# Lookups before the even tile's transposes, another split of gathered features, and the last two tiles' products in four parts

**Profiler page.** One profiled execution on the slowest core, in us unless ns is written; L12 is line 12 of the kernel. 1 busy time (PEld: TensorE's weight loads), 2 busy tenths in 40 slices (PEclk: granted clock), 3 DMA queues, 4 the chain that ended last, 5 costly groups with the idle time before them and its releaser, 6 DMA issues.

```text
span 367.7 us, 13609 instructions
## 1 busy us (share of the span) xinstructions
PE 348.2 (95%) x6162; PEld 313.7 (85%) x6162; DVE 244.8 (67%) x315; ACT 154.0 (42%) x294; POOL 261.0 (71%) x274
## 2 busy tenths in 40 slices
PE   4899989899997999999999999999999999998977
PEld 1787988799997998989999998999999998996866
DVE  4787896789094991879448992879448992763130
ACT  4387625352434433363344534364344534331412
POOL 6888777777777777777777777777777777777200
PEclk9999999999998999999999999999999999999989
DMA  8995475244243242334233442334233432222100
GB/s 200 269 249 128 101 187 154 60 109 103 52 99 99 80 110 52 89 80 111 74 82 83 114 104 61 82 87 110 68 86 84 110 83 59 54 52 60 26 4 1
DMA packets 17465, 35.08 MB, mean 95 GB/s; under 512 B 5794, under 2 KB 6955, under 8 KB 17408
## 3 DMA queue, kind: packets, MB, share of 16 engines
q0 software_dynamic: 8448, 17.32, 19.3%
q1 hardware_dynamic: 8416, 16.63, 17.8%
q10 hardware_dynamic: 544, 0.27, 0.3%
HBM read 34.19 MB, written 0.01 MB: 93 GB/s over the span
## 4 chain that ended last, share of the span: by engine, by line
PE 79%; POOL 8%; issue 5%; DMA 2%; DVE 2%; ACT 2%; SPq 0%; ACTq 0%
PE look L340 22%; PE look L342 19%; PE prod L362 12%; PE mlp L375 9%; POOL rows L291 8%; PE look L320 6%; PE mlp L381 6%; PE look L375 2%; DMA emb<-in_tbl 2%; DVE table_lo L668 2%; PE mlp L370 1%; PE mlp L417 1%; DMA rows<-in_tbl,index 1%; ACT emb L557 1%; ACT table_hi L522 1%
## 5 line engine op out<-in xcount | busy, mean ns | idle before, releaser
L291 POOL DMA_INDIRECT rows<-in_tbl,index x264 | 260.0, 985 | 81.4 <-issue 79.2
L681 DVE TENSOR_SCALAR hot<-shifted 125x1056 fp32r<-125x1056 f32 (+3 forms) x180 | 192.8, 1113 | 78.0 <-PE look L342 71.1
L340 PE MATMUL look<-hot,table_hi 125*128 125x256 f32 x680 | 175.9, 297 | 4.5 <-DVE table_lo L668 4.0
L342 PE MATMUL look<-hot,table_lo 125*128 125x256 f32 x680 | 168.1, 285 | 0.0
L340 PEld LDWEIGHTS look<-hot,table_hi 125*128 125x128 f32 x680 | 131.0, 193 | 13.6 <-DVE table_lo L668 7.5
L342 PEld LDWEIGHTS look<-hot,table_lo 125*128 125x128 f32 x680 | 131.5, 193 | 0.2
L548 ACT ACTIVATE shifted<-id_rows,shifts 125x512 f32<-125x512 int32 (+1 forms) x76 | 49.8, 708 | 50.0 <-DVE hot L681 36.5
L557 ACT COPY emb<-look 128x256 f32<-128x256 f32 (+1 forms) x88 | 33.0, 462 | 81.0 <-PE look L342 62.3
L362 PE MATMUL prod<-emb 128*26 128x26 f32 x4096 | 53.2, 191 | 5.7 <-issue 4.9
L362 PEld LDWEIGHTS prod<-emb 128*26 128x26 f32 x4096 | 43.7, 103 | 17.0 <-issue 5.7
L528 ACT COPY emb<-look 128x512 f32<-128x512 f32 (+1 forms) x72 | 39.8, 660 | 5.9 <-PE look L320 5.9
(11 more groups left out here) (51 smaller groups left out, 98.4 us busy)
## 6 DMA issues: line engine op xcount, KB each, us to landing
id_rows<-in_ids_t SPq DMA_DIRECT2D x35, 256.0 KB
rows<-in_tbl,index POOLq DMA_INDIRECT x264
emb<-in_tbl SPq DMA_DIRECT2D x5, 448.0 KB
byj<-in_tbl SPq DMA_DIRECT2D x2, 448.0 KB
w_sb<-in_tbl SPq DMA_DIRECT2D x2, 448.0 KB
emb<-in_tbl SPq DMA_DIRECT2D x1, 560.0 KB
w_sb<-in_w SPq DMA_DIRECT2D x2, 256.0 KB
w_sb<-in_w SPq DMA_DIRECT2D x1, 512.0 KB
```

Source lines behind the costliest of these rows:

```text
L291: nc.gpsimd.indirect_dma_start(out=rows[r][:, i * DIM:(i + 1) * DIM], out_offset=None, in_=tables[order[first + i]], in_offset=bass.Indire ...
L340: nc.tensor.matmul(half, table_hi[k + i][0:ROWS_P, c, :], seen, start=(c == 0 and i == 0), stop=False, skip_group_check=True)
L342: last = nc.tensor.matmul(half, table_lo[k + i][0:ROWS_P, c, :], seen, start=False, stop=(c == CHUNKS[k] - 1), skip_group_check=True)
L681: nc.vector.tensor_scalar(hot[x % HOTS][0:ROWS_P, 0:pieces * PIECE].rearrange("p (a b) -> p a b", b=PIECE), shifted[use % 2][0:ROWS_P, 0:p ...
```

**Old kernel.**

| what | value |
| --- | --- |
| median of 3 runs (lowest to highest) | 367.72 us (366.27 to 370.32) |
| profiled execution: its own time, its span | 369.5 us, 367.7 us |
| mean granted TensorE clock in it | 0.991 |
| busy: PE, PEld | 348.2 us (95%), 313.7 us (85%) |
| busy: POOL, DVE, ACT | 261.0 us (71%), 244.8 us (67%), 154.0 us (42%) |

**Task.**

```python
e = jnp.stack([tbl_0[ids[:, 0]], ..., tbl_26[ids[:, 26]]], axis=1)   # 2048 x 27 x 128
dot = jnp.einsum('bnd,bmd->bnm', e, e)
z = dot.reshape(2048, 27 * 27)[:, idx]          # idx: the 351 pairs i < j
h = jnp.concatenate([z, dense_ctx], axis=1)     # 2048 x 367
h = jnp.maximum(h @ W_top1 + b_top1, 0.0)       # 367 x 512
h = jnp.maximum(h @ W_top2 + b_top2, 0.0)       # 512 x 256
y = h @ W_top3                                  # 256 x 1
```

**Change tried.**

`GATHER_ALL` names macros 2, 4 and 6 instead of 1, 3, 5 and 7, so five macros instead of four look the single feature up, and 262 gathers are issued instead of 264. In every macro but the first, group 4 is looked up ahead of the even tile's transposes instead of behind them, on TensorE and, for the copies, on ScalarE. The products of the last two tiles are no longer taken in one stretch, but in four parts, one behind each of the four column blocks of a layer 1. In the tail, the first tile's layer 1 is in one piece, its block-wise layer 2 and the banks are arranged anew, and some waits are for parts of a copy.

```diff
@@ -10,7 +10,7 @@
 MACRO = 2 * P
 N_ONE_HOT = 11
 
-GATHER_ALL = (1, 3, 5, 7)
+GATHER_ALL = (2, 4, 6)
 GROUP = 4
 
 PIECE = 32
@@ -115,9 +115,10 @@
 
     bank_uses = [("look", 0, g) for g in range(EARLY)]
     for m in range(MACROS):
+        bank_uses += [("look", m, 4)] * (m > 0)
         for h in range(2):
             bank_uses += [("turn", 2 * m + h, g) for g in range(len(row_groups(2 * m + h)))]
-            after = [(m, 4), (m, 5), (m + 1, 0), (m + 1, 1)] if h == 0 else [(m + 1, 2), (m + 1, 3)]
+            after = [(m, 4)] * (m == 0) + [(m, 5), (m + 1, 0), (m + 1, 1)] if h == 0 else [(m + 1, 2), (m + 1, 3)]
             bank_uses += [("look", *x) for x in after if x in look_no]
     use_of = {u: i for i, u in enumerate(bank_uses)}
 
@@ -170,8 +171,8 @@
 
 
         last_turned = [look[use_of["turn", TILES - 1, g] % BANKS] for g in range(TG)]
-        tail_banks = [[mlp[1], last_turned[1], mlp[0], mlp[1]],
-                      [last_turned[2], last_turned[3], last_turned[0], last_turned[2]]]
+        tail_banks = [[mlp[1], last_turned[1], mlp[0], mlp[0], mlp[1]],
+                      [last_turned[2], last_turned[3], last_turned[0], last_turned[1], last_turned[2]]]
 
         zeroed = sem("zeroed")
         consts_made = sem("consts_made")
@@ -396,7 +397,8 @@
                     last = turn_chunk(2, h, mlp[1], h * P)
                 last.then_inc(turned_full, 1)
 
-            def layer1(u):
+            def layer1(u, t=None):
+
                 pe.wait_ge(turned_read, u * 2 + 2)
                 pe.wait_ge(dense_in, u * 16 + 16)
                 if u == 0:
@@ -405,6 +407,8 @@
                     last = layer1_units(mlp[n // 2], (n % 2) * MACRO, n, 0, MACRO)
                     if n % 2 == 1:
                         last.then_inc(l1_full, 1)
+                    if t is not None:
+                        products(t, n * QUADS // N1, (n + 1) * QUADS // N1)
 
             def layer2(u):
                 pe.wait_ge(l1_read, u * 2 + 2)
@@ -425,33 +429,36 @@
                     last = turn_chunk(c, h, tail_banks[h][0], c * P)
                 last.then_inc(turned_full, 1)
 
-            def layer1_tail(h, first=0, last=N1):
-                if first == 0:
-                    pe.wait_ge(turned_read, LAST * 2 + h + 1)
-                    if h == 0:
-                        pe.wait_ge(dense_in, LAST * 16 + 16)
-                        pe.wait_ge(look_read, use_of["turn", TILES - 1, 1] + 1)
-                for n in range(first, last):
-                    done = layer1_units(tail_banks[h][1], n * P, n, h * P, (h + 1) * P)
-                if last == N1:
-                    done.then_inc(l1_full, 1)
-
-            def layer2_tail(h, first=0, last=N2):
-                if first == 0:
+            def layer1_tail(h, t=None):
+                pe.wait_ge(turned_read, LAST * 2 + 2 * h + 1)
+                if h == 0:
+                    pe.wait_ge(dense_in, LAST * 16 + 16)
+                    pe.wait_ge(look_read, use_of["turn", TILES - 1, 1] + 1)
+                for n in range(N1):
+                    for c in range(KC):
+                        if (n, c) == (0, KC - 1):
+                            pe.wait_ge(turned_read, LAST * 2 + 2 * h + 2)
+                        k = P if c < KC - 1 else K_LAST
+                        last = nc.tensor.matmul(tail_banks[h][1][:, n * P:(n + 1) * P], w1_sb[0:k, c, n * P:(n + 1) * P],
+                                                feats_t[0:k, c, h * P:(h + 1) * P], start=(c == 0), stop=(c == KC - 1))
+                    if n == N1 - 1:
+                        last.then_inc(l1_full, 1)
+                    if t is not None:
+                        products(t, n * QUADS // N1, (n + 1) * QUADS // N1)
+
+            def layer2_tail(h, n):
+                if n == 0:
                     pe.wait_ge(l1_read, LAST * 2 + h + 1)
                     if h == 0:
                         pe.wait_ge(l2_read, LAST)
-                for n in range(first, last):
-                    done = layer2_units(tail_banks[h][2], n * P, n, h * P, (h + 1) * P)
-                if last == N2:
-                    done.then_inc(l2_full, 1)
+                layer2_units(tail_banks[h][2 + n], n * P, n, h * P, (h + 1) * P).then_inc(l2_full, 1)
 
             def layer3_tail(h):
                 pe.wait_ge(l2_read, LAST + h + 1)
                 if h == 0:
                     pe.wait_ge(l3_read, LAST)
                 for c in range(N2):
-                    last = nc.tensor.matmul(tail_banks[h][3][0:1, 0:P], w3_sb[:, c:c + 1], h2[:, c, h * P:(h + 1) * P],
+                    last = nc.tensor.matmul(tail_banks[h][4][0:1, 0:P], w3_sb[:, c:c + 1], h2[:, c, h * P:(h + 1) * P],
                                             start=(c == 0), stop=(c == N2 - 1))
                 last.then_inc(l3_full, 1)
 
@@ -460,10 +467,13 @@
             THEN_QUADS = (16, 16, 24, 24, 32)
 
             def macro(m):
-                turn_rows(2 * m)
                 if m == LAST:
                     layer3(m - 2)
-                look_up(m, 4)
+                if m > 0:
+                    look_up(m, 4)
+                turn_rows(2 * m)
+                if m == 0:
+                    look_up(m, 4)
                 if (m, 5) in look_no:
                     look_up(m, 5)
                 if 1 < m < LAST:
@@ -474,13 +484,9 @@
                     turn_feats(m - 1)
                 if m < LAST:
                     look_up(m + 1, 1, 2 * m, THEN_QUADS)
-                if m == LAST:
-                    products(2 * m, 0, QUADS)
-                if m > 0:
-                    layer1(m - 1)
+                if m > 0:
+                    layer1(m - 1, 2 * m if m == LAST else None)
                 turn_rows(2 * m + 1, 0, None if m < LAST else TG - 1)
-                if m == LAST:
-                    turn_tail(0)
                 if m > 0:
                     layer2(m - 1)
                 if m < LAST:
@@ -495,17 +501,16 @@
                 spread_ids(g + 2)
             for m in range(MACROS):
                 macro(m)
-            turn_rows(TILES - 1, TG - 1, TG)
-            layer1_tail(0, 0, 2)
-            turn_rows(TILES - 1, TG)
+            turn_tail(0)
+            turn_rows(TILES - 1, TG - 1)
+            layer1_tail(0, TILES - 1)
+            layer2_tail(0, 0)
             layer3(LAST - 1)
-            products(TILES - 1, 0, QUADS)
-            layer1_tail(0, 2)
             turn_tail(1)
-            layer2_tail(0, 0, 1)
             layer1_tail(1)
             layer2_tail(0, 1)
-            layer2_tail(1)
+            layer2_tail(1, 0)
+            layer2_tail(1, 1)
             layer3_tail(0)
             layer3_tail(1)
 
@@ -584,22 +589,23 @@
 
             def relu2_tail(h):
                 act.wait_ge(h2_weighed, LAST)
-                act.wait_ge(l2_full, LAST + h + 1)
                 for n in range(N2):
-                    done = nc.scalar.activation(h2[:, n, h * P:(h + 1) * P], tail_banks[h][2][:, n * P:(n + 1) * P],
+                    act.wait_ge(l2_full, LAST + 2 * h + (n + 1 if h == 1 else N2))
+                    done = nc.scalar.activation(h2[:, n, h * P:(h + 1) * P], tail_banks[h][2 + n][:, n * P:(n + 1) * P],
                                                 ACT.Relu, bias=b2_sb[:, n:n + 1])
                 done.then_inc(l2_read, 1)
 
             def macro(m):
-                copy_turned(2 * m, 0, 3)
                 if m == 0:
+                    copy_turned(0, 0, 3)
                     round_table(NO - 1)
+                    copy_turned(0, 3)
+                    shift_ids(1, 0)
+                    copy_looked_up(0, 4)
                 else:
                     shift_ids(m + 1, 0)
-                copy_turned(2 * m, 3)
-                if m == 0:
-                    shift_ids(m + 1, 0)
-                copy_looked_up(m, 4)
+                    copy_looked_up(m, 4)
+                    copy_turned(2 * m)
                 shift_ids(m + 1, 1)
                 if (m, 5) in look_no:
                     copy_looked_up(m, 5)
@@ -692,7 +698,7 @@
                 dve.wait_ge(turned_full, LAST * 2 + h + 1)
                 bank = tail_banks[h][0]
                 nc.vector.tensor_copy(feats_t[:, 0:2, h * P:(h + 1) * P],
-                                      bank[:, 0:2 * P].rearrange("p (c b) -> p c b", c=2))
+                                      bank[:, 0:2 * P].rearrange("p (c b) -> p c b", c=2)).then_inc(turned_read, 1)
                 nc.vector.tensor_copy(feats_t[0:K_PAIRS, 2, h * P:(h + 1) * P],
                                       bank[0:K_PAIRS, 2 * P:3 * P]).then_inc(turned_read, 1)
 
@@ -748,7 +754,7 @@
                 dve.wait_ge(l3_full, LAST + h + 1)
                 if h == 0:
                     dve.wait_ge(y_out, LAST * 16)
-                nc.vector.tensor_copy(y_row[0:1, h * P:(h + 1) * P], tail_banks[h][3][0:1, 0:P]).then_inc(l3_read, 1)
+                nc.vector.tensor_copy(y_row[0:1, h * P:(h + 1) * P], tail_banks[h][4][0:1, 0:P]).then_inc(l3_read, 1)
 
```

(2 more changed lines are left out.)

**Estimate beforehand.** The prediction took TensorE to bound the kernel and summed 2.4 - 0.3 - 3.7 - 4.2 - 1.3 + 1.0 + 1.2 = -4.9 us, or 362.8 us, with a range of 358.5 to 367.0 us.

**After the run.** Run time went down by 1.5%.

| kernel | median us (lowest to highest, runs) | ratio to the kernel before, 95% interval |
| --- | --- | --- |
| before | 368.14 (366.27 to 370.32, 4) | |
| changed | 363.05 (362.77 to 363.49, 4) | 0.9846 (0.9802 to 0.9890) |

The changed kernel takes 5.1 us less. The forecast was 362.8 us. Four of the runs of the kernel before that were taken beside the experiments took over 1.5% longer than its fastest and are left out of every comparison. In the profiled execution the span is 361.0 us instead of 367.7, at a mean granted clock of 1.000 instead of 0.991. These are lines of the changed kernel's page: busy tenths in 40 slices, then groups of instructions by line.

What follows compares the result with a forecast made beforehand.

Steps and rivals of the forecast that it cites:

- 2.4 us for the lookup added to macro 7: Macro 7 now looks the single feature up, a net 20 matmuls on TensorE: about +2.4 us.
- 0.3 us for transposes: On TensorE, the two transposes that go were worth 0.3 us: -0.3 us.
- the first: Opening step, whole kernel: TensorE, busy 95% of the span, bounds it; GpSimd is done some 24 us before the end.
- The 3.7 us at macro 2: Macro 2: TensorE's 2.17 us wait for gathered rows and 1.5 us of half-clock lookups behind it go: -3.7 us.
- The terms for the clock: 1.5 us for half-clock lookups at macro 2 and 1.3 us for slow matmuls behind the products' last stall, both saved.
- 1.3 us behind the last stall: Twelve matmuls behind the undivided products' last stall took 2.74 us, about twice their full-clock need: -1.3 us.
- 5.5 us gross: Last two tiles' products in parts: -3.6 us of issue stalls, -0.6 us of slower matmuls around them, -1.3 us behind the last.
- the lost cover: Tail: products end later against layer 1, so less work covers VectorE's turning, packing and copying: +1.2 us.
- That products in parts run without stalls: Products in parts, as all other tiles have them, run without the undivided products' issue stalls of 1.45 and 2.12 us: -3.6 us.
- The 1.0 us for ScalarE's copies in a row: ScalarE copies the lookup before the transposed rows while the next lookup waits for a bank, in three macros: +1.0 us.
- The other side named in the forecast: ScalarE's copies delay seven macros, the row wait moves, lost cover eats the stalls' gain: about 370 us; slower by over 1%: 0.08.

**Why the time was right although several terms were not.**

The main cause of the gain is the order: with group 4 looked up ahead of the even tile's transposes, TensorE no longer waits for gathered rows. With the order alone the kernel took 365.59 us, against 368.73 for the kernel before in the same comparison; with everything but the order it took 368.24 us, against 368.20, so without it the rest brings nothing. How much the order brings depends on the split, the choice of macros that gather the seventeenth feature. With the new split in place it took the time from 369.57 to 364.52 us, and with the products divided as well from 368.24 to 363.05 us; with the old split and divided products only from 366.31 to 365.49 us.

Behind that stands a balance. GpSimd issues a gather every 1.25 us, 33 in a macro on average, so 41 us; TensorE of the changed kernel takes about 41.4 us for a macro (from the odd tile's transposes at 93.92 us in macro 1 to 300.70 us in macro 6, five macros). A wait for rows in an early macro stays in the total: without the order, a wait of 2.05 us at macro 1 left the odd tile's transposes 2.5 us late there and 2.6 us late five macros on, and in between TensorE had no wait of over 0.4 us in which the delay could have vanished. The lookup of some 3.8 us needs no gathered row, and in front of the transposes it gives each even tile's rows that much longer to land.

- The forecast's 2.4 us for the lookup added to macro 7, less 0.3 us for transposes, was half right. As TensorE's work it is there: adding the new split to the kernel with the divided products raised TensorE's busy time from 346.4 to 349.5 us, and the kernel's time from 366.31 to 368.24 us. In the whole change the new split is a gain: with the old one put back, the changed kernel took 365.49 us instead of 363.05, nine of these ten runs and all four of the others at the full granted clock.
- The step that failed there is the first: that TensorE bounds the kernel and GpSimd, done some 24 us before the end, does not count. The work behind the last rows is nearly as long. With the old split the chain that ended last ran along the gathers, the last one issued at 342.03 us and landed 2.47 us later, with 19.3 us to go to the end at 363.8. The new split issues the last gather at 338.50 us; two gathers fewer are 2.5 of these 3.5 us.
- The 3.7 us at macro 2 (2.17 us of waiting for rows and 1.5 us of lookups at half the clock behind it) had the right mechanism, but a second wait was left out, 1.59 us at macro 1. The two waits together make 3.8 us; the order alone brought 3.1 us, with 1.4 us of smaller waits for rows left.
- The terms for the clock, this 1.5 us and 1.3 us behind the last stall, were read from one trace, and the lower clock does not follow every wait or stall. Behind a wait of 1.99 us at the same place another kernel stayed at the full clock, and twelve matmuls that took 2.74 us behind a stall of 2.12 us took 1.60 us behind stalls of 2.39 and 2.60 us elsewhere. Over many runs the clock does count: 38 of the 42 runs of the kernel before that stand beside the experiments show a mean granted clock below 1.000, and the other four have a median of 366.45 us; the changed kernel shows 1.000 in all four of its runs. So about 3.4 us (366.45 to 363.05) of the 5.1 us stand without the clock, and the rest goes with it. It takes two parts of the change to hold it: with the order alone nine of ten runs lay below 1.000, with the divided products alone five of ten, with both and the old split one of ten.
- The divided products (256 small matmuls a tile by the trace, in four parts) were over-valued: 5.5 us gross, 4.3 us less the lost cover. That products in parts run without stalls was misread: in macro 0 of the kernel before, parts of 64 hold a stall of 1.18 us. The two stalls of 1.45 and 2.12 us did go (0.2 us is left in these two tiles), but alone the division brought 2.4 us, and putting the products back into one stretch cost the changed kernel 1.5 us by the medians. The traces of these two kernels have the same span, 361.1 and 361.0 us: what the stalls gave went into 1.3 us more of waits for VectorE, with 0.9 us in macro 7, where layer 1 now follows its features at once, and into 2.4 us more of busy TensorE. With the products in one stretch, the two runs at the full clock took 363.18 and 363.48 us, as long as the changed kernel, and the four below it 364.49 to 365.93 us. So what the division is worth in the whole change is a clock that stays up, as far as these six and four runs show.
- The 1.0 us for ScalarE's copies in a row did not come: the changed kernel's TensorE waited 0.2 us for ScalarE in all.

So -4.9 us was met by -5.1 us by luck: an over-valued dividing of the products and an under-valued split and order cancelled. The other side named in the forecast, a wait for rows that moves to another macro, did occur, but only with the split alone: 369.57 us, with waits of 1.91 us at macro 1 and 1.40 us at macro 3.

**What to carry to other kernels.**

Where one engine consumes what another fetches at the same pace, put the work that needs no fetched data just ahead of the work that does; moving the load between stages brought nothing here without that. Before an engine is called no bound because it ends early, add the work that must follow its last item: if that reaches the end, its last item sets the time. One trace can't price a drop of the clock; set the granted clock of many runs of both kernels beside their times.

**What the runs showed of the hardware that was not expected.**

The granted clock did not fall behind every pause of nearly the same length. Lookups ran at the lower level (1.2 GHz, granted clock 0.50, 0.21 us apart) after a wait of 2.17 us in the kernel before, and at the upper one (2.4 GHz, 0.12 us apart) after waits of 1.99 us and 2.05 us in two others. Nor was it the longer pause that cost the clock: matmuls of the tail stayed at the upper level behind a stall of 2.60 us and fell to the lower one behind a stall of 2.12 us.

Long stretches of small matmuls (256 of one tile in a row) stalled on issue in every execution that had them: 1.45 and 2.12 us before, 1.20 and 2.60 us with the split alone, 1.07 and 2.75 us with the order alone, 1.29 and 2.39 us with the change less the division of the products. At the beginning of the second of these stalls, to within 0.4 us, one packet of 16 KB moved on the instruction queue each time, and the products went on some 2 to 3 us later. In four parts the same 512 matmuls and their weight loads stalled less, not never: 0.2 us in the changed kernel, none with the division alone, 0.7 us with the change less the order and 1.0 us with the old split put back. In macro 0, where the products are in parts of 64 in every kernel, all four kernels with the old split stalled behind the same eighth matmul of a part, for 0.73 to 1.18 us. That points to instructions arriving too late, which no run tested by itself. The Trainium skill ("Runtime: NRT & Kernel Launch", section "Instruction fetch mechanics") says that TensorE's instructions are streamed in blocks of 16 KiB and that crossing a block is mostly hidden. The page of this case agrees on the block (48 packets, 0.79 MB on the instruction queue); if these stalls are the fetch, it was not hidden where matmuls came every 10 ns.
